# The state scan of the last batch: decay written to two PSUM banks and read there, and the input product u*B moved to GpSimd

**Profiler page.** One profiled execution on the slowest core, in us unless ns is written; L12 is line 12 of the kernel. 1 busy time (PEld: TensorE's weight loads), 2 busy tenths in 40 slices (PEclk: granted clock), 3 DMA queues, 4 the chain that ended last, 5 costly groups with the idle time before them and its releaser, 6 DMA issues.

```text
span 457.4 us, 3800 instructions; the slowest of 8 cores (452.2 to 457.4 us)
## 1 busy us (share of the span) xinstructions
PE 341.4 (75%) x1131; PEld 190.2 (42%) x1131; DVE 373.5 (82%) x551; ACT 217.4 (48%) x402; POOL 140.6 (31%) x116
## 2 busy tenths in 40 slices
PE   0885999959979869769897798442578376776776
PEld 0654666636547445435454343121232122332324
DVE  2496355875066687998999999998987999999997
ACT  1364767736528679555656656120065322222220
POOL 2035111774203014464132132523409222222221
PEclk9997999988989989997999998875599699889889
DMA  8800000000000000714233173310046632334200
GB/s 215 284 1 3 23 0 1 0 0 2 0 1 2 0 0 13 173 36 70 86 89 82 60 103 82 92 46 0 0 98 163 161 115 92 92 92 94 46 1 23
DMA packets 14660, 27.87 MB, mean 61 GB/s; under 512 B 1824, under 2 KB 3168, under 8 KB 14256
## 3 DMA queue, kind: packets, MB, share of 16 engines
q1 hardware_dynamic: 13584, 26.96, 23.0%
q10 hardware_dynamic: 1056, 0.67, 0.5%
HBM read 26.94 MB, written 0.69 MB: 60 GB/s over the span
## 4 chain that ended last, share of the span: by engine, by line
DVE 56%; PE 27%; issue 8%; ACT 5%; DMA 2%; POOL 1%; DVEq 0%; SPq 0%; ACTq 0%
DVE hst L1678 17%; DVE hst L1689 7%; PE bank L1119 7%; PE bank L1042 4%; DVE dBx L1685 4%; DVE m_g L1635 3%; PE bank L1034 3%; PE bank L1036 2%; PE bank L1035 2%; DVE xs L1670 2%; DVE neg_max L1488 2%; DMA VO<-in_attn_o 2%; PE bank L1081 2%; DVE m_s L1649 1%; DVE hst L1542 1%
## 5 line engine op out<-in xcount | busy, mean ns | idle before, releaser
L665 POOL TENSOR_TENSOR xs<-xs,hst 128x512 f32<-128x512 f32 x32 | 41.7, 1302 | 158.5 <-DVE hst L1689 158.5
L1678 DVE TENSOR_TENSOR_SCAN hst<-dA,dBx 128x1024 f32<-128x1024 f32 x32 | 80.1, 2503 | 0.0
L1119 PE MATMUL bank<-PT,VO 128*128 128x512 f32 x128 | 67.3, 616 | 2.6 <-ACT PT L765 2.6
L1488 DVE TENSOR_REDUCE neg_max<-bank 128x1 f32<-128x512 f32 x64 | 43.7, 684 | 24.6 <-PE bank L1036 23.9
L813 ACT ACTIVATE Pb<-bank,neg_max 128x512 f32<-128x512 f32 x64 | 44.1, 690 | 32.9 <-DVE neg_max L1488 32.6
L1042 PE MATMUL bank<-ident,Pb 128*128 128x128 f32 x256 | 41.1, 286 | 17.4 <-DVE GT_lo L1454 16.8
L653 POOL TENSOR_TENSOR Pb<-Pb,rsum 128x512 f32<-128x512 f32 x22 | 25.8, 1173 | 86.9 <-DVE rsum L1493 86.8
L1034 PE MATMUL bank<-xnT_hi,GT_hi 128*128 128x512 f32 x64 | 45.5, 711 | 4.2 <-ACT Pb L813 2.6
L1042 PEld LDWEIGHTS bank<-ident,Pb 128*128 128x128 f32 x256 | 33.3, 149 | 35.5 <-issue 29.1
L896 ACT ACTIVATE dA<-delta,A_c 128x1022 f32<-128x1022 f32 x32 | 36.5, 1141 | 22.1 <-DVE hst L1678 16.5
L765 ACT ACTIVATE PT<-bank 128x512 f32<-128x512 f32 x64 | 38.0, 595 | 10.1 <-PE bank L1042 9.8
(11 more groups left out here) (232 smaller groups left out, 690.3 us busy)
## 6 DMA issues: line engine op xcount, KB each, us to landing
BCs<-rows SPq DMA_DIRECT2D x26, 512.0 KB, 4.8
Pb<-rows SPq DMA_DIRECT2D x6, 512.0 KB, 4.9
wB<-rows SPq DMA_DIRECT2D x8, 256.0 KB, 3.5
PT<-rows SPq DMA_DIRECT2D x8, 256.0 KB, 5.8
W1T<-in_W SPq DMA_DIRECT2D x1, 1024.0 KB, 10.7
W2T<-in_W SPq DMA_DIRECT2D x1, 1024.0 KB, 13.4
W3T<-in_W SPq DMA_DIRECT2D x1, 1024.0 KB, 15.5
VO<-in_attn_q SPq DMA_DIRECT2D x1, 576.0 KB, 6.4
```

Source lines behind the costliest of these rows:

```text
L665: pool.tensor_tensor(y[:, 1, :], y[:, 1, :], hst[:, k % 2, 1, :], ALU.add).then_inc(y_added.sem, 1)
L1119: ins = pe.matmul(YA[:], VO[:, m, h * P:(h + 1) * P], PT[:, h % 2, m, :], start=(h == 0 and m == 0), stop=(h == NH - 1 and m == NT - 1))
L1488: dve.tensor_reduce(neg_max[:, s % 4:s % 4 + 1], lg_bank(f"s{s}", a)[:], AX.X, ALU.max, negate=True).then_inc(max_ready.sem, 1)
L1678: dve.tensor_tensor_scan(flat(hst[:, k % 2]), flat(dA[:, k % 2]), flat(dBx[:, k % 2]), 0.0, ALU.mult, ALU.add).then_inc(scan_done.sem, 1)
```

**Timings so far.**

| | us |
|---|---|
| median of 3 runs | 460.12 |
| runs | 459.15, 460.12, 668.68 |
| profiled execution, its own time | 459.17 |
| span, first to last instruction, slowest core (core 2) | 457.4 |
| VectorE busy over the span | 373.5 (82%) |
| TensorE busy | 341.4 (75%) |
| ScalarE busy | 217.4 (48%) |
| GpSimd busy | 140.6 (31%) |

**Computes.**

```python
delta = softplus(xp[..., :1] * dt_w[:, 0] + dt_b)
Bm, Cm = xp[..., 1:17], xp[..., 17:]
dA  = exp(delta[..., None] * A)                       # (s, 256 channels, 16 states)
dBx = delta[..., None] * Bm[:, :, None, :] * xs[..., None]
def step(h, inp):                                     # over the 512 tokens
    dA_t, dBx_t, C_t = inp
    h = dA_t * h + dBx_t
    return h, einsum('bdn,bn->bd', h, C_t)
y = scan(step)... + xs * D
y = y * silu(z)
out = einsum('bse,de->bsd', y, out_w) + residual      # + experts(xn)
```

**Modification.** In the last stage (batch `LAST`) alone:

- dA is written by ScalarE to a pair of adjacent PSUM banks, and the scan reads it there. There is one such pair instead of two SBUF buffers, so the exponential of state k waits for the scan of state k-1, not k-2. The first column of each half is zeroed once by VectorE, ahead of the first exponential.
- dBx of states 1 to 15 is made by GpSimd, after its addition of state n-1 to y. State 0 stays on VectorE.
- So that two adjacent banks are free, the banks get other roles: the pair is YA and H1, and the transposes that used them (`b_epi3`, `b_experts`) use YB. The first W3 product of the last batch therefore waits until the output of the batch before has been read (`out_ready`), no longer only for its copy.

```diff
-        bank = [ctx.enter_context(nc.psum_tensor(f"bank{i}", [P, 512], F32)) for i in range(8)]
-        LG = bank[0:2]
-        TP = [bank[2], bank[7]]
-        YA = bank[3]
-        YB = bank[4]
-        H1, H2 = bank[5:7]
+        def psum(name, banks=1):
+            return ctx.enter_context(nc.psum_tensor(name, [P, banks * 512], F32))
+        LG = [psum("bank0"), psum("bank1")]
+        TP = [psum("bank2")]
+        pair = psum("bank34", 2).rearrange("p (m t) -> p m t", m=2)
+        YB, H2 = psum("bank5"), psum("bank6")
+        TP.append(psum("bank7"))
+        YA, H1 = pair[:, 0, :], pair[:, 1, :]
...
+        def dA_of(k, b):
+            return pair if b == LAST else dA[:, k % 2]
...
-        E_tail, O_tail = H1, (*LG, *TP)
+        E_tail, O_tail = YB, (*LG, *TP)
... GpSimd
+            def times_B(k, b):
+                if k == 1:
+                    pool.wait_ge(dBx_ready.sem, dBx_ready.now(b, 1))
+                else:
+                    pool.wait_ge(scan_done.sem, scan_done.now(b, k - 1))
+                bufs = bc_bufs(b)
+                pool.wait_ge(bc_loaded[b][k % bufs], 16 * (k // bufs + 1))
+                pool.tensor_tensor(dBx[:, k % 2], u[:], bc_of(k, b)[:, 0:1, :].broadcast_to([P, NHALF, S]),
+                                   ALU.mult).then_inc(dBx_ready.sem, 1)
...
                     elif kind == "s2" and n <= NS:
                         if n >= 1:
                             add_y(n - 1, b)
+                        if n + 1 < NS and b == LAST:
+                            times_B(n + 1, b)
... ScalarE
-                    if k >= 2:
+                    if b == LAST:
+                        if k == 0:
+                            act.wait_ge(decay_zeroed, 1)
+                        else:
+                            act.wait_ge(scan_done.sem, scan_done.now(b, k))
+                    elif k >= 2:
                         act.wait_ge(scan_done.sem, scan_done.now(b, k - 1))
-                    act.activation(dA[:, k % 2, :, 1:S], delta[:, :, 1:S], ACT.Exp, ...)
+                    act.activation(dA_of(k, b)[:, :, 1:S], delta[:, :, 1:S], ACT.Exp, ...)
... TensorE
                 if j == MOVED:
-                    pe.wait_ge(ybT_ready.sem, ybT_ready.before(b))
+                    pe.wait_ge(out_ready.sem, out_ready.before(b))
... VectorE
                 if n == "u":
                     dve.wait_ge(u_ready.sem, u_ready.now(b, NHALF))
-                    if b < LAST:
+                    if b == LAST:
+                        dve.wait_ge(h1_free.sem, h1_free.now(b, h1_at(b, "xp")))
+                        dve.memset(pair[:, :, 0:1], 0.0).then_inc(decay_zeroed, 1)
+                    else:
...
-                    dve.tensor_tensor_scan(flat(hst[:, k % 2]), flat(dA[:, k % 2]), flat(dBx[:, k % 2]), 0.0, ALU.mult,
+                    dve.tensor_tensor_scan(flat(hst[:, k % 2]), flat(dA_of(k, b)), flat(dBx[:, k % 2]), 0.0, ALU.mult,
                                            ALU.add).then_inc(scan_done.sem, 1)
-                if n < NS:
+                if n < NS and (b < LAST or n == 0):
                     ...
                     dve.tensor_tensor(dBx[:, n % 2], u[:], bc_of(n, b)[:, 0:1, :].broadcast_to([P, NHALF, S]),
                                       ALU.mult).then_inc(dBx_ready.sem, 1)
```

More of the change, by code:

```diff
@@ L357, in program @@
         vln_ready = Sem("vln_ready", 1)
+        decay_zeroed = plain("decay_zeroed")
         delta_ready = Sem("delta_ready", NHALF)
@@ L501, in program @@
         N_ST_ATT = 4
-        ST = lambda n: bank[3 + n] if n < N_ST_ATT else YB
+        ST = lambda n: (YA, H1, YB, H2)[n] if n < N_ST_ATT else YB
         block = ctx.enter_context(nc.Block())
@@ L893, in s1 @@
                         act.wait_ge(delta_ready.sem, delta_ready.now(b, NHALF))
-                    if k >= 2:
+                    if b == LAST:
[4 more added lines that the diff above has]
+                    elif k >= 2:
                         act.wait_ge(scan_done.sem, scan_done.now(b, k - 1))
-                    act.activation(dA[:, k % 2, :, 1:S], delta[:, :, 1:S], ACT.Exp, scale=A_c[:, k:k + 1]).then_inc(dA_ready.sem, 1)
+                    act.activation(dA_of(k, b)[:, :, 1:S], delta[:, :, 1:S], ACT.Exp, scale=A_c[:, k:k + 1]).then_inc(dA_ready.sem, 1)
             def m1(n, b):
@@ L1282, in b_experts @@
                 pe.wait_ge(ybT_ready.sem, ybT_ready.now(b, 1))
-                pe.wait_ge(h1_free.sem, h1_free.now(b, h1_at(b, "xp")))
                 for t in range(NT):
@@ L1298, in b_epi3 @@
                 for t in range(NT):
-                    ins = pe.transpose(YA[:, t * P:(t + 1) * P], ybT[:, t * P:(t + 1) * P], ident[:])
+                    ins = pe.transpose(E_tail[:, t * P:(t + 1) * P], ybT[:, t * P:(t + 1) * P], ident[:])
                 ins.then_inc(out_full.sem, 1)
@@ L1702, in b_epi3 @@
                 dve.wait_ge(sres_ready.sem, sres_ready.now(b, 1))
-                dve.tensor_tensor(xo.rearrange("p t d -> p (t d)"), YA[:], sres.rearrange("p t d -> p (t d)"),
+                dve.tensor_tensor(xo.rearrange("p t d -> p (t d)"), E_tail[:], sres.rearrange("p t d -> p (t d)"),
                                   ALU.add).then_inc(out_ready.sem, 1)
```

**Effect.** The kernel now needs 3.2% less time.

| | before | after |
|---|---|---|
| median of 4 runs, us | 459.63 | 444.32 |
| profiled execution, its own time, us | 459.17 | 444.62 |
| span of the slowest core, us | 457.4 | 442.8 |

The ratio of after to before is 0.9675 with a 95% interval of 0.965 to 0.9699: 3.2% faster. One of the four runs before, 668.68 us, is a slow execution; the ratio goes without it, and the median of the other three is 459.15 us, so the gain is 14.8 to 15.3 us. The time of 444.3 us lies inside the predicted range of 443.5 to 452, near its lower end.

A forecast was written before the change was run, and what follows sets the result against it. The prediction took a full VectorE to set the last stage's pace, with GpSimd's loop slightly longer after the move: 460.1 - 14.2 (fifteen shorter steps) + 0.8 (start) = 446.7 us, range 443.5 to 452.

The forecast's parts named there:

- That VectorE's work sets the pace and 1.12 us of it can go: Last stage: VectorE is full at 5.75 us a step; moving u*B, 1.12 us, saves at most 16.8 us.
- That PSUM is what makes the move pay: Last stage: with dA in PSUM the scan should run beside GpSimd's product; only the product with C can still collide.
- strongest way to no gain: Last stage: GpSimd excludes the scan even with dA in PSUM; 7.05 us a step, 480 us; over 2% slower 0.06.
- That GpSimd's loop comes out slightly the longer of the two: Last stage, one step: GpSimd's loop 4.9 us, perhaps 0.1 less; VectorE's own sum 4.63 plus about 0.1.
- The size of the step: Last stage: the two engines meet at 4.75 to 4.9 us, taken as 4.8; fifteen steps give 14.2 us.
- The loss at the start: Before the last stage's scans: first exponential waits for the zeroing, delaying the tanh and a silu, about 0.8 us once.

**Why the prediction was right, and what it mis-sized.**

The kernel's median became 15.3 us lower (459.63 to 444.32 us); 446.7 us had been forecast, with a saving of 13.4. The main cause is that the product u*B, 1.12 us of each of fifteen steps, left VectorE, which had been busy all through the last stage, and that GpSimd could do it at the same time as the scan (2.35 us beside 2.27), because the scan reads dA from PSUM. The stage's step fell from 5.744 to 4.739 us, fifteen times, 15.07 us in all.

- **That VectorE's work sets the pace and 1.12 us of it can go: right.** With dA in PSUM but u*B left on VectorE the kernel took 457.9 us and its step 5.65 us; so of the 1.005 us that a step lost, 0.91 are the move of u*B, and 0.10 are the scan no longer waiting for GpSimd's addition. The move gives 0.91 and not 1.12 because the operation behind the scan, now the product with C that reads its result, starts 0.12 us later after it (2.32 us after the scan's start, where u*B started 2.20 after it), and because GpSimd's loop adds 0.08.
- **That PSUM is what makes the move pay: right.** With u*B on GpSimd but dA back in SBUF the kernel took 473.1 us, slower than before the change: the step was 6.73 us (6.67 in the mean of fifteen), GpSimd's u*B stood at 4.34 us instead of 2.35 because it waited for the scan, and the product with C at 3.19 us instead of 1.21 because it waited for u*B. The prediction's strongest way to no gain was this same row of scan, addition, u*B and product with C one after another, at 7.05 us a step, even with dA in PSUM; with dA in PSUM it did not come. The Trainium skill, "SBUF — State Buffer", section "SBUF: two separate sides", says that VectorE with two SBUF inputs and GpSimd take a shared port pair in turn, each for a whole instruction. The runs agree: the 4.34 us are 2.0 of waiting, nearly all that was left of the scan, and then a whole product of 2.35.
- **That GpSimd's loop comes out slightly the longer of the two: right.** The prediction gave GpSimd's loop (addition, u*B, product with C) 4.8 to 4.9 us and VectorE's own chain 4.73. With half of u*B left out the step fell to 4.66 us, VectorE's own; with half of VectorE's gated product left out it stayed at 4.74 us and the product with C only waited longer, 1.58 us instead of 1.31. The Trainium skill, "GPSIMD Engine Reference", section "3.1 Elementwise — side-by-side cycle accounting", has a two-input float32 addition 1.96 times as long on GpSimd as on VectorE at 2048 elements. The product here agrees: 2354 against 1194 ns at 1024 elements, a ratio of 1.97.
- **The size of the step: 4.8 us forecast, 4.74 measured, 0.9 us over fifteen steps.** VectorE's own chain was put at 4.73 us and is 4.66, because the 5.75 us that it was worked out from held 0.1 us in which the scan waited for GpSimd (2.38 us recorded, 2.28 where it is free), and the change took that away too. GpSimd's loop was summed from whole durations, 4.9 us, and is 4.74: the addition's record of 1.27 us has u*B starting 1.23 us after it, and the product with C, by the end of its record less its own 1.21 us, begins its work about 0.14 us before the recorded end of u*B.
- **The loss at the start: wrong step.** The prediction took 0.8 us off the saving once, since the first exponential waits for the zeroing and delays a tanh, and a silu behind it. The exponential did start later (358.62 us against 357.17 on the same core) and the tanh ended at 360.25, but the silu that follows in VectorE's order started at 359.64 and did not wait: it takes the result of an earlier tanh. What showed instead is a loss of 0.04 us, the zeroing itself; from VectorE's dBx of state 0 behind it to the first scan it is 2.34 us on all eight cores, before and after. The first scan of a core does move from trace to trace, for another reason: from the bias of delta to that scan the cores took 13.2 to 15.2 us before and 13.5 to 15.6 after, and in this stretch VectorE's product for u, for one, takes 0.69 or 1.64 us by whether GpSimd's expert-weight products run beside it.

Of the 2.4 us between the forecast and the time, 0.9 are the step and 0.8 the start. The remaining 0.7 were not traced to a cause; 0.5 of them is that the median before came out at 459.63 us with one run more, instead of the 460.12 that the forecast started from.

**What to carry to other kernels.**

Before work moves from VectorE to GpSimd, ask of each VectorE operation that will run beside it whether both its inputs lie in SBUF; here that question was worth 29 us, the difference between 444.3 and 473.1 us. One operand in PSUM was enough here to free the scan, the longest operation of the step. The work that GpSimd takes over then costs the step nothing as long as its loop (here 3.6 us of GpSimd's own work and the 1.14 us of the one product that must alternate with it) is no longer than what is left on VectorE; here it was longer by 0.08 us. A step that is read from the trace already holds the waits that a change may remove, so for the new sum take the durations that the operations have where they wait for nothing.

**What the runs showed of the hardware that was not expected.**

Waiting for the other engine's SBUF reads is recorded as duration, on both engines: one GpSimd product of 128x1024 has 2.35 us where it is free and 4.34 where it waits, and VectorE's product with C 1.21, 1.31, 1.58 and 3.19 us in four kernels with the same work. The idle column beside them does not show it, and the chain of waits calls the whole stretch of u*B and the product behind it "issue" (3.38 us a step after the change). ScalarE's exponential was no slower into PSUM than into SBUF, 1.12 against 1.14 us.
